# Second attention's front: six-round written-out pipeline, two projection banks, latent weight applied to channel rows

## The diff under test

The front's loop becomes plain code for the 8 tiles, with one function for each step and an order of steps on each engine. The projection goes to two banks, 336 columns and 128 columns, each in double buffer, and the copy of the 464 columns to a buffer is left out: ACT and DVE read the banks. The weight of the latents' norm is no longer multiplied in on token rows: it is the scale of two copies of ACT, of the turned keys and of the attention's output. The mean and variance of the index key, and the root mean squares (now by scaled squares on ACT), take one DVE instruction behind the statistics instead of three. The index key's affine takes two DVE instructions instead of three. The rotary part takes three DVE instructions of 128 columns, over the two keys side by side, instead of six of 64. Copies of the rotary key, the latents and the turned keys go from DVE to ACT. The host's tables and weight columns are put in the order that this needs; the second layer's other stages keep their instructions. Two pairs of semaphores of the feed-forward part before it become one each, with the same order of waits.

```diff
         ikt = k2("ikt", [P, N])
-        vl = k2("vl", [P, NT, KVR])
+        keys = k2("keys", [P, NT, 256])
...
-        fturn, fproj, fout = ps[0:2], ps[2:4], ps[4:6]
+        fturn, fproj_a, fproj_b, fout = ps[2], (ps[3], ps[0]), (ps[4], ps[1]), ps[5:7]
...
-            def fsteps(t, x, on):
-                if on(1):
-                    gp.wait_ge(f_bn, t)
-                    gp.tensor_tensor(fs[1 - x][:, 12:15], fs[1 - x][:, 8:11], half[:, 0:3], ALU.pow).then_inc(f_rstd, 1)
-
-            skewed(gp, fsteps)
+            for t in range(NT):
+                gp.wait_ge(f_bn, t + 1)
+                gp.tensor_tensor(fs[t % 4][:, 7:10], fs[t % 4][:, 4:7], half[:, 0:3], ALU.pow).then_inc(f_rstd, 1)
...
+            def front_tanh(t):
+                if t >= 2:
+                    act.wait_ge(f_y, t - 1)
+                act.activation(fsg[t % 2][:, :], xtok[:, t, :], ACT.Tanh, scale=0.5).then_inc(f_sig, 1)
+            def front_upper(t):
+                act.wait_ge(f_yt, t + 1)
+                if t >= 2:
+                    act.wait_ge(f_p, t - 1)
+                act.activation(fyhi[t % 2][:, :, :].rearrange("p a b -> p (a b)"), fturn[:, 0:C], ACT.Copy).then_inc(f_hi, 1)
+            def front_squares(t):
+                act.wait_ge(f_p, t + 1)
+                act.activation(junk[:, 0:QR], fproj_a[t % 2][:, 0:QR], ACT.Square, scale=QR ** -0.5, accum_out=fs[t % 4][:, 2:3])
+                act.activation(junk[:, QR:QR + KVR], fproj_a[t % 2][:, QR:QR + KVR], ACT.Square, scale=KVR ** -0.5,
+                               accum_out=fs[t % 4][:, 3:4]).then_inc(f_sq, 1)
+            def front_copies(t):
+                act.activation(keys[:, t, KVR:P], fproj_a[t % 2][:, 256:320], ACT.Copy).then_inc(f_cp, 1)
+                act.activation(iw[:, t, :], fproj_a[t % 2][:, 320:336], ACT.Copy, scale=H ** -0.5)
+            def front_scaled(t):
+                act.wait_ge(f_rstd, t + 1)
+                if t >= 2:
+                    act.wait_ge(f_t, t - 1)
+                act.activation(vl[:, t, :], fproj_a[t % 2][:, QR:QR + KVR], ACT.Copy, scale=fs[t % 4][:, 9:10])
+                act.activation(qrs[t % 2][:, :], fproj_a[t % 2][:, 0:QR], ACT.Copy, scale=fs[t % 4][:, 8:9])
+                act.drain().then_inc(f_qrs, 1)
+            def front_turned(t):
+                act.wait_ge(f_t, t + 1)
+                cols = slice(t * P, (t + 1) * P)
+                act.activation(qrhi[:, 0, cols], fout[t % 2][:, 0:P], ACT.Copy, scale=lnw[:, 0:1])
+                act.activation(qrhi[0:QR - P, 1, cols], fout[t % 2][0:QR - P, P:2 * P], ACT.Copy, scale=lnw[0:QR - P, 1:2])
+                act.activation(kct[:, cols], fout[t % 2][:, 2 * P:3 * P], ACT.Copy, scale=lnw[:, 2:3])
+                act.activation(ikt[:, cols], fout[t % 2][:, 3 * P:4 * P], ACT.Copy)
+                act.drain().then_inc(f_hi2, 1)
+            for i in range(NT + 6):
+                if 0 <= i - 4 < NT:
+                    front_squares(i - 4)
+                    front_copies(i - 4)
+                if 0 <= i - 6 < NT:
+                    front_turned(i - 6)
+                if 0 <= i - 4 < NT:
+                    front_scaled(i - 4)
+                if i < NT:
+                    front_tanh(i)
+                if 0 <= i - 2 < NT:
+                    front_upper(i - 2)
             def split_q(n, x):
                 act.wait_ge(in_q[x], (n - x) * 8 + 16)
...
-                act.activation(ot1[:, s * T:(s + 1) * T], pv_pair[:, 0:T], ACT.Copy).then_inc(a_o, 1)
+                act.activation(ot1[:, s * T:(s + 1) * T], pv_pair[:, 0:T], ACT.Copy, scale=lnw[:, 3:4]).then_inc(a_o, 1)
...
+            dve.wait_ge(in_f, 16 * 6)
+            def front_y(t):
+                dve.wait_ge(f_sig, t + 1)
+                if t >= 2:
+                    dve.wait_ge(f_yt, t - 1)
+                gated(fy[t % 2][:, :], fsg[t % 2][:, :], t, 1, t // 2).then_inc(f_y, 1)
+            def front_lower(t):
+                dve.wait_ge(f_hi, t + 1)
+                if t >= 2:
+                    dve.wait_ge(f_p, t - 1)
+                dve.tensor_tensor(fylo[t % 2][:, :, :].rearrange("p a b -> p (a b)"), fturn[:, 0:C],
+                                  fyhi[t % 2][:, :, :].rearrange("p a b -> p (a b)").bitcast(F32), ALU.subtract).then_inc(f_lo, 1)
+            def front_statistics(t):
+                dve.wait_ge(f_p, t + 1)
+                ch.step(dve.bn_stats(fs[t % 4][:, 16:22], fproj_b[t % 2][:, 0:P]))
+                ch.did(dve.bn_aggr(fs[t % 4][:, 0:2], fs[t % 4][:, 16:22]))
+            def front_variances(t):
+                dve.wait_ge(f_sq, t + 1)
+                ch.wait()
+                dve.tensor_scalar(fs[t % 4][:, 4:7], fs[t % 4][:, 1:4], 1e-6, None, ALU.add).then_inc(f_bn, 1)
+            def front_key(t):
+                dve.wait_ge(f_rstd, t + 1)
+                key = keys[:, t, P:256]
+                ch.step(dve.scalar_tensor_tensor(key, fproj_b[t % 2][:, 0:P], fs[t % 4][:, 0:1], ikw[:, :], ALU.subtract, ALU.mult))
+                ch.did(dve.scalar_tensor_tensor(key, key, fs[t % 4][:, 7:8], ikb[:, :], ALU.mult, ALU.add))
+            def front_rotary(t):
+                dve.wait_ge(f_cp, t + 1)
+                ch.wait()
+                both = keys[:, t, KVR:192]
+                swapped = both.rearrange("p (a h f) -> p a h f", h=2, f=16)[:, :, ::-1, :]
+                part = ropes[:, t % 2, :].rearrange("p (a h f) -> p a h f", h=2, f=16)
+                ch.did(dve.tensor_tensor(rp[:, 0, :], both, ropec[:, t % 2, :], ALU.mult))
+                ch.did(dve.tensor_tensor(rp[:, 1, :].rearrange("p (a h f) -> p a h f", h=2, f=16), swapped, part, ALU.mult))
+                ch.wait()
+                dve.tensor_tensor(both, rp[:, 0, :], rp[:, 1, :], ALU.add).then_inc(f_ki, 1)
+            def front_qr_lower(t):
+                dve.wait_ge(f_hi2, t + 1)
+                cols = slice(t * P, (t + 1) * P)
+                for n, rows, low in ((0, P, qrlo[:, cols]), (1, QR - P, qrhi[QR - P:P, 1, cols])):
+                    last = dve.scalar_tensor_tensor(low, fout[t % 2][0:rows, n * P:(n + 1) * P], lnw[0:rows, n:n + 1],
+                                                    qrhi[0:rows, n, cols].bitcast(F32), ALU.mult, ALU.subtract)
+                last.then_inc(f_lo2, 1)
+            for i in range(NT + 5):
+                if i < NT:
+                    front_y(i)
+                if 0 <= i - 3 < NT:
+                    front_key(i - 3)
+                if 0 <= i - 2 < NT:
+                    front_statistics(i - 2)
+                if 0 <= i - 1 < NT:
+                    front_lower(i - 1)
+                if 0 <= i - 5 < NT:
+                    front_qr_lower(i - 5)
+                if 0 <= i - 2 < NT:
+                    front_variances(i - 2)
+                if 0 <= i - 3 < NT:
+                    front_rotary(i - 3)
             barrier(dve, 3)
             dve.sem_inc(i_acc, 6)
...
+            def front_turn_y(t):
+                pe.wait_ge(f_y, t + 1)
+                if t:
+                    pe.wait_ge(f_lo, t)
+                for c in range(KC):
+                    last = pe.transpose(fturn[:, c * P:(c + 1) * P], fy[t % 2][:, c * P:(c + 1) * P], ident[:, :])
+                last.then_inc(f_yt, 1)
+            def front_project(t):
+                pe.wait_ge(f_lo, t + 1)
+                if t >= 2:
+                    pe.wait_ge(f_qrs, t - 1)
+                    pe.wait_ge(f_ki, t - 1)
+                for bank, at, width in ((fproj_a[t % 2], 0, 336), (fproj_b[t % 2], 336, P)):
                     n = 0
                     for c in range(KC):
                         for yt, wt_ in ((fyhi, wfhi), (fylo, wfhi), (fyhi, wflo)):
+                            last = pe.matmul(bank[:, 0:width], yt[t % 2][:, c, :], wt_[:, c, at:at + width], start=(n == 0), stop=(n == 5))
                             n += 1
+                last.then_inc(f_p, 1)
+            def front_turn_out(t):
+                pe.wait_ge(f_qrs, t + 1)
+                pe.wait_ge(f_ki, t + 1)
+                if t >= 2:
+                    pe.wait_ge(f_lo2, t - 1)
+                bank = fout[t % 2]
+                pe.transpose(bank[:, 0:P], qrs[t % 2][:, 0:P], ident[:, :])
+                pe.transpose(bank[0:QR - P, P:2 * P], qrs[t % 2][:, P:QR], ident[:, :])
+                for n in range(2):
+                    last = pe.transpose(bank[:, (2 + n) * P:(3 + n) * P], keys[:, t, n * P:(n + 1) * P], ident[:, :])
+                last.then_inc(f_t, 1)
+            for i in range(NT + 3):
+                if 0 <= i - 1 < NT:
+                    front_project(i - 1)
+                if i < NT:
+                    front_turn_y(i)
+                if 0 <= i - 3 < NT:
+                    front_turn_out(i - 3)
             barrier(pe, 3)
...
-    order = np.concatenate([np.arange(64, 128), _P64])
-    r["wf"] = _chan(np.concatenate([g["L1_attn_q_a_w"], kva[:KVR], kva[KVR:][_P64], ikw_[order], g["L1_attn_idx_wproj_w"]]))
```

(93 more changed lines are left out.)

## The program it belongs to

```python
qr = _rmsnorm(hidden_states @ q_a_w.T, q_a_ln_w)                 # 192 channels
ckv = hidden_states @ kv_a_w.T
c_kv, k_pe = (ckv[..., :KVR], ckv[..., KVR:])                    # 64 + 64 channels
k_pe = _rope(k_pe[:, :, None, :], cos, sin)
kv = (_rmsnorm(c_kv, kv_a_ln_w) @ kv_b_w.T).reshape(b, s, H, NOPE + VDIM)
ik = _layernorm(hidden_states @ idx_wk_w.T, idx_kn_w, idx_kn_b)  # 128 channels
ik_pe = _rope(ik[:, :, None, :ROPE], cos, sin)[:, :, 0, :]
ik = jnp.concatenate([ik_pe, ik[..., ROPE:]], -1)
iw = hidden_states @ idx_wproj_w.T * IH ** (-0.5)                # 16 channels
```

## The kernel as it stood

| | |
|---|---|
| median of 3 runs | 1048.85 us (1048.48 to 1051.21) |
| the profiled execution, by its time | 1050.16 us |
| the profiled execution, by its span | 1048.4 us |
| granted TensorE clock, mean of the span | 0.934 |
| busy PE, DVE, ACT, POOL | 894.0, 712.5, 563.2, 459.2 us |

### Profiler output for the unedited kernel

One profiled execution on the slowest core, in us unless ns is written; L12 is line 12 of the kernel. 1 busy time (PEld: TensorE's weight loads), 2 busy tenths in 40 slices (PEclk: granted clock), 3 DMA queues, 4 the chain that ended last, 5 costly groups with the idle time before them and its releaser, 6 DMA issues.

```text
span 1048.4 us, 14074 instructions
## 1 busy us (share of the span) xinstructions
PE 894.0 (85%) x4389; PEld 650.0 (62%) x4392; DVE 712.5 (68%) x1624; ACT 563.2 (54%) x1427; POOL 459.2 (44%) x398
## 2 busy tenths in 40 slices
PE   4899899998999899999677656999723999999897
PEld 2557677886788668877444433666412677776586
DVE  6784987688767786433476476788588666666554
ACT  2334455555564645567678443333346767676653
POOL 0014555464634655320078413899551454544000
PEclk9999999999999999999999765899855999999999
DMA  6100000100001010210410001000011000000000
GB/s 215 31 0 36 16 26 16 45 17 26 16 29 33 1 38 4 88 69 1 163 48 2 30 1 67 23 20 23 3 46 45 7 6 6 7 6 1 1 9 32
DMA packets 16078, 32.74 MB, mean 31 GB/s; under 512 B 6033, under 2 KB 9361, under 8 KB 14993
## 3 DMA queue, kind: packets, MB, share of 16 engines
q1 hardware_dynamic: 16016, 31.98, 9.1%
HBM read 30.93 MB, written 1.05 MB: 30 GB/s over the span
## 4 chain that ended last, share of the span: by engine, by line
PE 52%; DVE 21%; POOL 9%; ACT 7%; issue 7%; DVEq 1%; ACTq 1%; DMA 0%; POOLq 0%; SPq 0%
PE ps L1717 8%; PE ps L2029 4%; PE ps L1747 4%; POOL ish L660 4%; PE ps L1710 4%; PE ps L1732 3%; PE ps L2064 3%; PE ps L2118 3%; PE ps L1774 3%; PE ps L2037 2%; DVE df L1209 2%; PE ps L1790 2%; PE ps L1751 2%; DVE df L1204 2%; PE ps L1761 2%
## 5 line engine op out<-in xcount | busy, mean ns | idle before, releaser
L1717 PE MATMUL ps<-yhi,whi 128*128 128x512 f32 x192 | 88.0, 459 | 15.0 <-DVEq L1227 8.5
L1717 PE MATMUL ps<-yhi,wlo 128*128 128x512 f32 x192 | 77.2, 402 | 0.0
L1717 PE MATMUL ps<-ylo,whi 128*128 128x512 f32 x192 | 76.7, 399 | 0.0
L1085 ACT ACTIVATE p<-ps,negm 128x128 f32<-128x128 f32 (+1 forms) x128 | 52.8, 423 | 41.7 <-DVE negm L1607 41.7
L697 POOL TENSOR_TENSOR ish<-ish,tabs 128x512 f32<-128x512 f32 x28 | 35.7, 1274 | 87.6 <-DVE ish L1626 87.6
L542 POOL TENSOR_TENSOR rshq<-rshq,tabqs 128x512 f32<-128x512 f32 x16 | 20.5, 1281 | 118.8 <-DVE rshq L1226 118.8
L513 POOL TENSOR_TENSOR nf<-nf,nb 128x256 f32<-128x256 f32 x24 | 22.9, 953 | 106.6 <-DVE db L1183 106.6
L1607 DVE TENSOR_REDUCE negm<-ps 128x1 f32<-128x128 f32 (+1 forms) x128 | 39.7, 353 | 42.6 <-PE ps L2031 42.6
L1040 ACT ACTIVATE ps<-ps 128x384 f32<-128x384 f32 x64 | 25.7, 422 | 67.6 <-PE ps L1992 67.6
L1732 PE MATMUL ps<-wo,ot 128*128 128x256 f32 x256 | 60.7, 380 | 0.7 <-ACT ot L787 0.7
L782 ACT ACTIVATE pta<-ps 128x512 f32<-128x512 f32 x32 | 19.1, 598 | 71.7 <-PE ps L1761 71.6
(11 more groups left out here) (340 smaller groups left out, 2843.2 us busy)
## 6 DMA issues: line engine op xcount, KB each, us to landing
wst<-in_wset SPq DMA_DIRECT2D x16, 384.0 KB, 3.1
hw<-in_hw SPq DMA_DIRECT2D x1, 4608.0 KB, 14.3
ust<-in_w SPq DMA_DIRECT2D x3, 1024.0 KB, 5.0
wvst<-in_wv SPq DMA_DIRECT2D x4, 512.0 KB, 3.9
wo<-in_wo SPq DMA_DIRECT2D x8, 256.0 KB, 2.7
wtern<-in_w SPq DMA_DIRECT2D x2, 1024.0 KB, 5.8
wi<-in_wi SPq DMA_DIRECT2D x16, 128.0 KB, 2.0
kt<-in_kt SPq DMA_DIRECT2D x4, 256.0 KB, 4.5
```

Of the source, the lines that this page charges most:

```text
L1085: act.activation(p1[h][:, cols], score_bank[h][:, cols], ACT.Exp, bias=negm1[h][:, q:q + 1], accum_out=sums1[h][:, q:q + 1]).then_inc(a_ex ...
L1717: last = pe.matmul(out_[:, :], wt[x][:, c, mt * P:(mt + 1) * P], yt[:, c, w * HALF:(w + 1) * HALF], start=(m == 0), stop=(m == 5))
```

## A guess before measuring

VectorE, busiest in the front, would get shorter work, leaving ScalarE or a projection-to-lower-part loop to set rounds: 2.5 + 8 x 5.2 + 7.5 = 51.6 us against 57.6, 6 us less, 8 with a warm index projection; 1041 us, between 1034 and 1049.

## Measured

Change in run time: -0.93%.

The changed kernel takes 1038.71 us (median of 7 runs, 1036.93 to 1044.11) where the kernel before took 1049.15 us in the same runs (1048.48 to 1051.21): 10.4 us less, a ratio of 0.9907 with a 95% interval of 0.9888 to 0.9927. Its profiled execution has a span of 1036.8 us.

The account below looks back on a forecast made before the run.

Parts of the forecast that it names:

- 5.9 us a tile, going to 4: VectorE's work in the front: 47.28 us over eight tiles before, estimated at 4 us a tile after the change.
- the denser rounds to lift TensorE to full clock: In the front, TensorE at 0.64 of full clock was expected to rise with denser rounds, after a slow start.
- a round of 5.2 us: Forecast time of one tile's round in the changed front, as against 7.3 us before.
- The 7.3 us a round of the kernel before: Front before: two rounds between the same VectorE rotary instruction took 14.5 us, taken as 7.3 us each.
- The forecast's own terms: Front time as start 2.5 us, eight rounds and end 7.5 us; 51.6 us in all with rounds of 5.2 us.
- The end: The front's last part after its eight rounds, about 7.5 us, expected to stay as it was.
- the 6 that the sum gave: Forecast gain in the front: 57.6 us before less 51.6 us after, 6 us.
- the 2 us added for another stage: Some gain where the index projection starts on a warm TensorE, which took the forecast gain from 6 to 8 us.
- a loop of projection, turn, upper part and lower part: In the front, this loop or ScalarE was to set the round after the change, at 5.2 us.
- 4.6 us at the low clock and 2.8 us at full clock: TensorE's time for a tile's projection in the front: six products of 336 columns and six of 128.
- The strongest way to a slower time: Rival: TensorE stays at low clock, its 6.6 us a tile set the front's round, 1054 us; slower had chance 0.12.

## Looking back

### Why the prediction was right, and where its steps were not

The time was forecast at 1041 us, between 1034 and 1049; it measured 1038.7 us. The direction and the cause held: VectorE has less to do for a tile, so a round gets shorter. That the sum came so near was in part luck: several of its terms were off and made up for one another.

The main cause: the change shortened VectorE's list. VectorE was busy 40.77 us of the front's 57.57 us before and 26.74 of 48.47 us after, 5.1 and 3.3 us a tile. With the old order of the steps kept, swapping the long steps for the short ones took the front from 53.2 us (with ScalarE's copy of the latents out of the way) to 44.0 us; adding 19.2 us of VectorE work whose output nothing uses took those 44.0 us to 60.2 us, and the kernel from 1035.4 to 1053.2 us. The Trainium skill, in "Perfetto Trace Analysis", section "Identifying the Most-Contended Engine", takes the engine with the highest occupancy as the one to shorten first; in the front before that was VectorE (40.77 us; TensorE had 29.88 us of products and 21.21 us of weight loads), and the runs agree.

The gain of 9.1 us in the front is the sum of three parts, on one path from the old kernel to the new:

| step | front, us | difference |
|---|---|---|
| before | 57.6 | |
| latents' copy no longer ahead of the next tanh | 53.2 | -4.4 |
| shorter steps, two banks, no hardware loop, old order | 44.0 | -9.2 |
| six-round order, with the projection behind the rotary part (the change) | 48.5 | +4.5 |

Point by point:

- The prediction put VectorE at 5.9 us a tile, going to 4. The cut was 1.8 us, as it said (1.9); the level was too high since its window reached past the front.
- It did not name a return trip that the change also took out: VectorE's next gate waited for a tanh that ScalarE could make only after copying the latents that VectorE had finished last. Moving that one copy in the old kernel gave 4.4 us, with VectorE's work unchanged.
- It expected the denser rounds to lift TensorE to full clock. That step failed: the granted clock was 0.50 to 0.53 from 610 to 630 us, with the products of a projection taking 3.2 us there; it was 0.95 in 586 to 600 us, right after the feed-forward part. With four spare products a round on TensorE the clock was 1.00 in 600 to 620 us and the front 41.0 us, so the clock was worth 7.5 us that the change did not get (5.7 us by the medians). The Trainium skill, "TensorE: Matmul & The Clock Gate", part 1, says that the default is throttled and that activity releases it; the run with spare products agrees.
- It expected a round of 5.2 us. The mean from the first to the last projection was (625.97 - 590.03) / 7 = 5.13 us, but no round was like that: 3.0, 4.3 and 4.5 us while the pipeline filled, at full clock at first, then 6.2, 5.5, 6.2 and 6.2 us. The mean came out by luck, because the fast start made up for slow rounds.
- The 7.3 us a round of the kernel before, which this was held against, came from two late rounds. The mean from its first to its last projection was (635.14 - 591.07) / 7 = 6.30 us, so a round lost 1.2 us and not 2.1. The forecast's own terms, 2.5 + 8 x 7.3 + 7.5 = 68.4 us, would not have given the 57.6 us of the front before.
- The end was put at 7.5 us. In the front after, 48.5 - 2.5 - 8 x 5.13 leaves 5.0 us for it. So the front lost 9.1 us and not the 6 that the sum gave, and the 2 us added for another stage, of which the last point tells, brought the total near.
- It took ScalarE, or a loop of projection, turn, upper part and lower part, as what sets the round. That loop was there, but its lower part starts 4.1 us into a round of 6.2 us (613.53 to 617.62 us). The rest was a step that the forecast did not have: the next projection waits for the rotary part of the tile two back, which stands last in VectorE's round, though the bank's last reader stands much earlier. When the projection waited for that reader instead, the front fell from 48.5 to 36.5 us, the clock rose to 1.00 and the kernel took 1027.8 us. The same wait explains the 4.5 us that the new order cost: with the short steps in the old order the projection waited for its own tile's lower part in all eight tiles (7.7 us) and never for the rotary part, while in the change the rotary part is all that it waited for in 600 to 630 us (8.4 us, five tiles). The old order with the earlier release was not run.
- The TensorE products were sized too high: 4.6 us at the low clock and 2.8 us at full clock were forecast, 3.2 and 1.8 us measured. It took whole records, which overlap: at the low clock it counted 0.43 us for a product of 336 columns and a weight load of 0.33 us for one of 128, where the products started 0.28 and 0.21 us apart.
- The strongest way to a slower time, TensorE at the low clock with 6.6 us a tile, came half true: the clock was low, but TensorE had about 4.5 us of work in a round of 6.2 us and did not fill it.
- Two us were added outside the front, for a start of the index projection on a warm TensorE. What follows the front took 400.8 us as against 402.2 us before, and 400.7 to 402.9 us in the other runs: not shown.

Open: the part of the hardware loop, and of the two banks as such, in the 9.2 us was not measured apart. Work put back on VectorE cost 0.84 us of front for each us where nothing used it, and 0.65 us where it was the copy of the projected columns, for which ScalarE's squares then waited. At these rates the 12.6 us cut make 8.2 to 10.6 us, which leaves little room for the others.

### What to carry to other kernels

Where several engines pass a tile around, put work back or take it away on the busiest engine to see whether its list sets the round; here each microsecond put back on it cost 0.65 to 0.84. When steps are put in a new order, follow for each wait which earlier step really frees the buffer: a release placed at the end of a step instead of at the last reader cost more (12 us with the clock that went with it) than the shorter steps gained. And test an order by itself: the new one cost 4.5 us that the shorter steps hid. The cost lay in the late release: with that moved, the front of the new order took 36.5 us, against 44.0 us for the old order with the same steps.

### What the runs showed of the hardware

More work made TensorE faster: 32 products that no result uses (four of them take 1.10 us together) took the granted clock in 600 to 620 us from 0.50 to 0.67 up to 1.00, a projection from 3.2 to 1.8 us and the kernel from 1038.7 to 1033.0 us. In the trace at full clock the products of a projection start 0.16 us apart with 336 columns and 0.11 us apart with 128, at the low clock 0.28 and 0.21 us.
